# Ternary layers of the chains turn x instead of the scaled input, the first attention projects its values through scaled weights, and the engine queues are ordered with other durations

### What is the reference?

```python
x = x + 0.5 * L0_ffn(layernorm(x))     # sigmoid(xr Wr) * (relu(xk Wk)^2 Wv), xr, xk mix each token with the one before
x = x + L0_attn(layernorm(x))          # one head of 128: softmax(q k / sqrt(8)) v, projected, plus bias
x = x + 0.5 * L0_ffn(layernorm(x))
x = x + 0.5 * L1_ffn(layernorm(x))     # ternary weights
x = x + L1_attn(layernorm(x))          # 16 heads of 64, position table added to the keys
x = x + 0.5 * L1_ffn(layernorm(x))
# ternary weights: delta = 0.7 * mean(|w|); 1 where w > delta, -1 where w < -delta, else 0; times alpha
# layernorm(x) = (x - mean) / sqrt(var + 1e-5), without weights
```

### What does the change do?

In the ternary layer of the chains, TensorE turns x itself, while VectorE takes its statistics. The mean is taken off the weights instead: every output's row of ternary weights has its mean subtracted when the weights are prepared, and the deviation is applied in the update, which is two operations, one for each half of the tokens. In the first attention, the probabilities are no longer turned: the product of the probabilities (as they are) with the projection's weights, scaled per row by the reciprocal of the denominator, comes out turned, and one product of it with the values gives the projected output. The scaling of the weights is two operations of VectorE per sequence, each right after its half of the exponentials. The planner has one hop for each engine in place of one for all, other durations for nearly every step, and other starts, ranks, leads and filler constants; three pieces of the split of the second attention's weights are on VectorE in place of four. The final ternary layer, in the loop, still normalises first, and its weights are the new ones. The pairs' instructions are the same, only their place in the queues can move.

```diff
 
-STARTS = (0.77, 4.65, 6.38, 8.64)
-FIRST_WEIGHTS, LOADED = 4.3, (8.0, 9.0, 22.0, 18.5, 8.0)
-HOP, CHAIN, PLACED = 0.467, 0.404, 0.503
-LEAD, SLACK = (1.61, 0.25, 0.0, 0.18, 2.33, 0.92, 1.67, 0.02, 0.11), 0.257
-RANK = (-1, -1, 3, 1, 6, 8, -1, 24, -1)
+STARTS = (2.29, 6.72, 6.44, 7.51)
+FIRST_WEIGHTS, LOADED = 6.5, (8.0, 9.0, 22.0, 18.5, 8.0)
+HOPS_IN = (0.29, 0.13, 0.03, 0.68, 2.15)
+LEAD, SLACK = (0.11, 0.25, 0.0, 0.0, 0.57, 0.72, 0.31, 0.48, 0.61), 0.199
+RANK = (-1, -1, -1, 2, 3, 2, -1, 2, 1)
 NEVER = 1e6
-DVE_PIECES = (0, 1, 2, 3)
+DVE_PIECES = (1, 3, 5)
 NORM, UPDATE = "dve", "dve"
...
-        xA, v0, orow = tile(0, 1), tile(2, 1), tile(3, 1)
-        prob, probT = tile(4, 2), tile(6, 2)
+        xA, v0, shares = tile(0, 1), tile(2, 1), tile(3, 1)
+        prob, mixed = tile(4, 2), tile(6, 2)
...
 
-        def tern_w_pe(pe):
+        def tern_sum_pe(pe):
             pe.wait_ge(u["attn0_w_ready"], 2)
-            pe.wait_ge(u["tern_w_loaded"], 16 * 2)
-            pe.transpose(banks[TERN_BANK][:, 0:P], w_raw[:, TW, :], ident[:, :]).then_inc(u["tern_wT_ready"], 1)
             pe.wait_ge(u["tern_abs"], 1)
             pe.matmul(banks[TERN_BANK][:, P:P + 1], ones[:, :], tern[:, 0:1], start=True, stop=True
                       ).then_inc(u["tern_sum"], 1)
@@ -300,14 +298,22 @@
                 dve.wait_ge(u["tern_chain"], count[0])
 
             dve.wait_ge(u["tern_sum"], 1)
-            dve.wait_ge(u["tern_wT_ready"], 1)
             chained(dve.tensor_scalar(tern[:, 1:2], at[:, P:P + 1], 1.0 / (C * C), 0.7, ALU.mult, ALU.mult))
             chained(dve.tensor_scalar(tern[:, 2:3], tern[:, 1:2], -1.0, None, ALU.mult))
-            chained(dve.tensor_scalar(tern_neg[:, :], at[:, 0:P], tern[:, 2:3], None, ALU.is_lt))
-            chained(dve.scalar_tensor_tensor(out=wT[:, TW, :], in0=at[:, 0:P], scalar=tern[:, 1:2],
+            chained(dve.tensor_scalar(tern_neg[:, :], w_raw[:, TW, :], tern[:, 2:3], None, ALU.is_lt))
+            chained(dve.scalar_tensor_tensor(out=tern_w[:, :], in0=w_raw[:, TW, :], scalar=tern[:, 1:2],
                                              in1=tern_neg[:, :], op0=ALU.is_gt, op1=ALU.subtract))
-            dve.tensor_scalar(wT[:, TW, :], wT[:, TW, :], alpha_b[:, 0:1], 0.5, ALU.mult,
-                              ALU.mult).then_inc(u["tern_w_ready"], 1)
+            chained(dve.tensor_reduce(tern[:, 3:4], tern_w[:, :], AX_X, ALU.add))
+            chained(dve.tensor_scalar(tern[:, 2:3], tern[:, 3:4], -1.0 / C, None, ALU.mult))
+            chained(dve.tensor_scalar(tern_w[:, :], tern_w[:, :], tern[:, 2:3], alpha_b[:, 0:1], ALU.add, ALU.mult))
+
+        def tern_turn_pe(pe):
+            pe.wait_ge(u["tern_chain"], 7)
+            pe.transpose(banks[TERN_BANK][:, 0:P], tern_w[:, :], ident[:, :]).then_inc(u["tern_wT_ready"], 1)
+
+        def tern_turned_act(act):
+            act.wait_ge(u["tern_wT_ready"], 1)
+            act.activation(wT[:, TW, :], banks[TERN_BANK][:, 0:P], ACT.Copy, scale=0.5).then_inc(u["tern_w_ready"], 1)
 
         def late_setup_pool(pool):
...
         LN = "stats moments var_ready rstd xn_ready t_ready"
-        LN_PLAN = (("dve", "stats", 0.4), ("dve", "moments", 0.15), ("pool", "deviation", 0.96),
-                   (NORM, "normalise", 1.15 if NORM == "pool" else 0.6), ("pe", "turn", 0.22))
-        BIAS_PLAN = (("pool", "bias", 0.7, SIDE),)
+        LN_PLAN = (("dve", "stats", 0.57), ("dve", "moments", 0.34), ("pool", "deviation", 1.05),
+                   (NORM, "normalise", 1.6 if NORM == "pool" else 0.72), ("pe", "turn", 0.22))
...
             PLAN = LN_PLAN + BIAS_PLAN + (
-                ("act", "turned", 0.27), ("pe", "queries", 0.43), ("pe", "values", 0.43, SIDE), ("act", "queries", 0.27),
-                ("act", "values", 0.27, SIDE), ("pe", "scores", 0.85), ("dve", "maxima", 0.6), ("act", "exp", 0.9),
-                ("pe", "turn probs", 0.43), ("act", "turned probs", 0.48), ("dve", "denominators", 0.1, SIDE),
-                ("pe", "weigh", 0.85), ("act", "divide", 0.32), ("pe", "project", 0.43), ("dve", "update", 0.34))
+                ("act", "turned", 0.38), ("pe", "queries", 0.43), ("pe", "values", 0.45, SIDE), ("act", "queries", 0.38),
+                ("act", "values", 0.38, SIDE), ("pe", "scores", 0.85), ("dve", "maxima", 0.69), ("act", "exp 0", 0.68),
+                ("dve", "share 0", 0.52, SIDE), ("act", "exp 1", 0.68), ("dve", "share 1", 0.52), ("pe", "mix", 0.9),
+                ("act", "mixed", 0.59), ("pe", "weigh", 0.86), ("dve", "update", 0.42))
 
             def pe(eng, step, s):
                 A, B = CHAIN_BANKS[s][at]
...
                     mm.then_inc(q["s_ready"], 1)
-                elif step == "turn probs":
+                elif step == "mix":
+
                     eng.wait_ge(q["v_copied"], s + 1)
+                    if shared(s, at):
+                        eng.wait_ge(q["exp_ready"], J * (s + 1))
                     for j in range(J):
-                        eng.wait_ge(q["exp_ready"], J * (s + 1) if shared(s, at) else J * s + j + 1)
+                        eng.wait_ge(q["share_ready"], J * s + j + 1)
                         for c in range(J):
-                            mm = eng.transpose(halves(A, S)[:, c, j * P:(j + 1) * P],
-                                               prob[:, s, j * S + c * P:j * S + (c + 1) * P], ident[:, :])
-                    mm.then_inc(q["pT_ready"], 1)
+                            mm = eng.matmul(halves(A, S)[:, c, j * P:(j + 1) * P],
+                                            prob[:, s, j * S + c * P:j * S + (c + 1) * P],
+                                            shares[:, s, j * C:(j + 1) * C], start=True, stop=True)
+                    mm.then_inc(q["mix_ready"], 1)
                 elif step == "weigh":
-                    eng.wait_ge(q["pT_copied"], s + 1)
-                    for j in range(J):
-                        for c in range(J):
-                            mm = eng.matmul(two(bank_b(s, at))[:, j, :], probT[:, s, c * S + j * P:c * S + (j + 1) * P],
-                                            v0[:, s, c * P:(c + 1) * P], start=(c == 0), stop=(c == J - 1))
-                    mm.then_inc(q["o_ready"], 1)
-                elif step == "project":
-
-
-                    eng.wait_ge(q["o_copied"], J * (s + 1))
-                    for j in range(J):
-                        mm = eng.matmul(two(bank_b(s, at))[:, j, :], orow[:, s, j * C:(j + 1) * C], wT[:, WP, :],
-                                        start=True, stop=True)
+                    eng.wait_ge(q["mixed"], s + 1)
+                    for c in range(J):
+                        mm = eng.matmul(bank_b(s, at), v0[:, s, c * P:(c + 1) * P], mixed[:, s, c * S:(c + 1) * S],
+                                        start=(c == 0), stop=(c == J - 1))
                     mm.then_inc(q["y_ready"], 1)
 
             def act(eng, step, s):
...
                     eng.copy(v0[:, s, :], bank_a(s, at)).then_inc(q["v_copied"], 1)
-                elif step == "exp":
+                elif step in ("exp 0", "exp 1"):
+                    j = int(step[-1])
                     eng.wait_ge(q["max_ready"], s + 1)
-                    for j in range(J):
-                        eng.activation(prob[:, s, j * S:(j + 1) * S], halves(B, S)[:, j, :], ACT.Exp,
-                                       bias=nmax0[:, s, j:j + 1],
-                                       accum_out=den0[:, s, j:j + 1]).then_inc(q["exp_ready"], 1)
-                elif step == "turned probs":
-                    eng.wait_ge(q["pT_ready"], s + 1)
-                    eng.copy(probT[:, s, :], banks[A][:, :]).then_inc(q["pT_copied"], 1)
-                elif step == "divide":
-                    eng.wait_ge(q["den_ready"], s + 1)
-                    eng.wait_ge(q["o_ready"], s + 1)
-                    for j in range(J):
-                        eng.activation(two(orow[:, s, :])[:, j], two(bank_b(s, at))[:, j], ACT.Copy,
-                                       scale=rden0[:, s, j:j + 1]).then_inc(q["o_copied"], 1)
+                    eng.activation(prob[:, s, j * S:(j + 1) * S], halves(B, S)[:, j, :], ACT.Exp,
+                                   bias=nmax0[:, s, j:j + 1], accum_out=den0[:, s, j:j + 1]).then_inc(q["exp_ready"], 1)
+                elif step == "mixed":
+                    eng.wait_ge(q["mix_ready"], s + 1)
+                    eng.copy(mixed[:, s, :], banks[A][:, :]).then_inc(q["mixed"], 1)
 
             def dve(eng, step, s):
                 if step == "stats":
...
                                       negate=True).then_inc(q["max_ready"], 1)
-                elif step == "denominators":
-                    eng.wait_ge(q["exp_ready"], J * (s + 1))
-                    eng.reciprocal(rden0[:, s, :], den0[:, s, :]).then_inc(q["den_ready"], 1)
+                elif step in ("share 0", "share 1"):
+                    j = int(step[-1])
+                    eng.wait_ge(q["exp_ready"], J * s + j + 1)
```

(95 more changed lines are left out.)

22 lines of the change are left out of this document (12 added, 10 removed).

### Where does the old version spend its time?

One profiled execution on the slowest core, in us unless ns is written; L12 is line 12 of the kernel. 1 busy time (PEld: TensorE's weight loads), 2 busy tenths in 40 slices (PEclk: granted clock), 3 DMA queues, 4 the chain that ended last, 5 costly groups with the idle time before them and its releaser, 6 DMA issues.

```text
span 241.4 us, 6841 instructions; the slowest of 8 cores (239.9 to 241.4 us)
## 1 busy us (share of the span) xinstructions
PE 228.9 (95%) x1798; PEld 216.0 (89%) x1798; DVE 160.4 (66%) x429; ACT 151.2 (63%) x354; POOL 89.4 (37%) x143
## 2 busy tenths in 40 slices
PE   6899999898899999999999999999999999999983
PEld 6688798778789999999999999999999999999972
DVE  4667478679998875869757766665876666654131
ACT  5355782589885778686657787763887786334200
POOL 3474247646765322345323323322333322220002
PEclk9799999999999999999999999999999999999999
DMA  4871000013221312111320222221032321100000
GB/s 123 185 231 46 1 3 1 1 46 87 58 57 40 74 44 51 44 47 44 72 63 18 65 53 68 70 68 44 5 87 48 90 67 44 47 2 0 25 0 22
DMA packets 13771, 12.91 MB, mean 53 GB/s; under 512 B 1646, under 2 KB 13608, under 8 KB 13608
## 3 DMA queue, kind: packets, MB, share of 16 engines
q1 hardware_dynamic: 13588, 12.42, 20.9%
q10 hardware_dynamic: 148, 0.07, 0.1%
HBM read 3.49 MB, written 0.52 MB: 17 GB/s over the span
## 4 chain that ended last, share of the span: by engine, by line
PE 87%; issue 4%; ACT 3%; POOL 2%; DVE 2%; POOLq 0%; DVEq 0%; ACTq 0%
PE bank L1116 24%; PE bank L1100 7%; PE bank L1101 6%; PE bank L1079 6%; PE bank L1122 6%; PE bank L1172 3%; PE bank L1061 3%; PE bank L1062 3%; PE bank L1063 3%; PE bank L1034 2%; PE bank L409 2%; PE bank L457 2%; PE bank L451 2%; PE bank L458 2%; PE bank L463 2%
## 5 line engine op out<-in xcount | busy, mean ns | idle before, releaser
L1351 POOL TENSOR_TENSOR qk_parts<-k_sum,qk_parts 64x256 fp32r<-64x256 f32 x64 | 46.7, 730 | 72.8 <-ACT qk_parts L1256 67.6
L1116 PE MATMUL bank<-v,p 128*128 128x96 f32 x512 | 64.7, 274 | 0.1
L1116 PEld LDWEIGHTS bank<-v,p 128*128 128x128 f32 x512 | 61.5, 191 | 1.7 <-issue 0.9
L1283 DVE TENSOR_REDUCE nm<-bank 128x2 f32<-128x512 f32 x64 | 44.0, 688 | 24.5 <-PE bank L1079 24.0
L1218 ACT ACTIVATE p<-bank 128x512 f32<-128x512 f32 x64 | 35.8, 595 | 19.3 <-PE bank L1101 18.4
L1100 PE MATMUL bank<-qk_parts 128*128 128x256 f32 x128 | 34.4, 298 | 0.1
L1264 ACT ACTIVATE qk_parts<-bank,bqkv 64x256 fp32r<-64x256 f32 x64 | 30.0, 469 | 5.1 <-PE bank L1063 2.9
L1101 PE MATMUL bank<-qk_parts 128*128 128x256 f32 x128 | 32.3, 281 | 0.0
L1322 DVE SCALAR_TENSOR_TENSOR qk_parts<-bank,bqkv,qk_parts 64x256 fp32r<-64x256 f32 x64 | 30.6, 479 | 1.7 <-ACT qk_parts L1264 0.6
L1079 PE MATMUL bank<-qk_parts 128*128 128x256 f32 x128 | 28.9, 307 | 0.1
L1256 ACT CAST qk_parts<-k_sum 64x256 fp32r<-64x256 f32 x64 | 25.9, 404 | 2.6 <-DVE k_sum L1335 1.1
(11 more groups left out here) (137 smaller groups left out, 416.7 us busy)
## 6 DMA issues: line engine op xcount, KB each, us to landing
qk_parts<-qk_parts SPq DMA_DIRECT2D x64, 128.0 KB, 2.5
outputs<-in_L_attn_W_qkv SPq DMA_DIRECT2D x1, 1536.0 KB, 12.7
qk_parts<-m_rows SPq DMA_DIRECT2D x64, 1.0 KB
wout<-in_L_attn_W_out SPq DMA_DIRECT2D x1, 512.0 KB
out<-x SPq DMA_DIRECT2D x4, 128.0 KB, 1.9
x<-in_x SPq DMA_DIRECT2D x1, 384.0 KB, 5.3
w_raw<-in_L_attn_w_qkv SPq DMA_DIRECT2D x1, 192.0 KB, 4.4
x<-in_x SPq DMA_DIRECT2D x1, 128.0 KB, 2.1
```

What stands on the lines that cost most here:

```text
L1116: mm = eng.matmul(o_pair()[:, par, j, :], p1[:, t.slot, par, c, j * P:(j + 1) * P], v1[:, c, 2 * t.pr + par, :], start=(c == 0), stop=(c = ...
L1283: eng.tensor_reduce(nm1[:, t.slot, par * J:(par + 1) * J], halves(MAX_BANK, S), AX_X, ALU.max, negate=True).then_inc(q["max_ready"], 1)
L1351: eng.tensor_tensor(k_parts[r, par, t.pr, :], k_sum[r, t.slot, :], k_ones[r, par, t.pr, :].bitcast(F32), ALU.subtract).then_inc(q["k_lo_re ...
```

### How fast was the old version?

| | before |
|---|---|
| median of 3 runs | 244.3 us (243.93 to 248.45) |
| the profiled execution's own time | 244.05 us |
| span of its slowest core | 241.4 us |
| TensorE busy in the span | 228.9 us (95%) |
| VectorE, ScalarE, GpSimd busy | 160.4, 151.2, 89.4 us |
| spans of the 8 cores | 239.9 to 241.4 us |

### Did it help?

Slower: a run takes 1.5% more time than it did.

The changed kernel takes 248.62 us (median of 4 runs, 248.42 to 249.73), against 244.91 us for the kernel before in the same comparison. The ratio is 1.0153, with a 95% interval of 1.0108 to 1.0197: 3.7 us slower, where 3 us faster was forecast. The profiled execution took 248.42 us, and the span of its slowest core is 246.7 us (244.8 to 246.7 over the eight cores, 239.9 to 241.4 before).

The account below looks back on a forecast made before the run. TensorE was taken to bound the kernel from 72 to 230 us; about a third of 10.3 us of earlier idle time and filler, 3 us, would come back: 244.3 - 3 = 241.3 us, range 238.0 to 244.0.

Parts of the forecast that it names:

- the change touches nothing from 72 to 230 us: Stretch where TensorE is busy 157.69 of 158.00 us: claimed untouched, so the change could win only by an earlier start.
- the shortened steps: Ternary layer and first attention before the pairs: claimed on the path to the pairs' start, near 3 and 0.7 us less.
- the layers gain 3 us per chain: Ternary layer: normalise, turn, copy and projection leave its serial path, the update becomes two operations; near 3 us per batch.
- a third of the 10.3 us of idle time and filler: TensorE, 12 to 72 us: idle 0.48 and 3.53 us plus 6.3 us of filler; about a third, 3 us, expected back.
- the first attention gains 0.7 us: First attention: loses a projection and a division (two of 364 ns), gains one weight scaling like a 401 ns normalise.
- the strongest way to the slower side: New queue order puts a late batch's step before the first pairs' work; filling stalls 8 us beyond savings, 252 us; slower: 0.04.
- the 2% that was given 0.74: Whole kernel: the chance that its time stays within 2% of the kernel before was put at 0.74.

### Why was the prediction wrong: the new order of the queues costs more than the new layers win?

**The outcome and its main cause.** The forecast was 241.3 us, 3 us faster; measured was 248.6 us against 244.9, 3.7 us slower (ratio 1.0153, interval 1.0108 to 1.0197). The main cause is the order in which the new planner constants put the engines' queues. With the old layers and the new planner the kernel took 252.2 us, 7.1 us above the kernel before (ratio 1.0289); with the new layers in the queues of before it took 246.3 us (ratio 1.0044), so by the two ratios 1.1 of the 1.53% go with the new queues and their filler. The loss lies in two places. From pair 12 to pair 30 the pairs run in 92.2 us in place of 90.0, and that is shown to be the pairs' order. Ahead of pair 12 another 3.5 us are lost, and there the new layers alone, in the old queues, lose 3.2 us too. No kernel tried with the new planner's order, or with the new layers, was faster than the kernel before.

**That the change touches nothing from 72 to 230 us.** This is the step that failed first. The pairs' instructions are the same, but the program that plans the chains' order plans theirs too, from the constants that changed, and it moved. Between 120 and 180 us, where there are almost only pairs, the three kernels with a new order of the pairs recorded 495 to 498 matmuls on their slowest cores, and all four kernels that held the old order, whatever their layers and chains, 508 to 511 (509 before the change). From pair 12 to pair 30 it is 92.2 us in place of 90.0, or 2.5% of the pace. With only the pairs' order put back, that stretch took 89.8 us again and the changed kernel 247.2 us, 1.4 us less. A busy TensorE (157.69 of 158.00 us before, 156.25 after) was taken as proof that the stretch could not become slower. The busy time stays near full with 45 matmul records fewer (1,317 to 1,272); the weight loads' busy time, 153.00 us before and 149.00 after, does not hide it.

**That the shortened steps lie on the path by which the chains end and the pairs begin.** The path was named, but not who is served on it. The forecast took the chains to come out as before, only sooner. The new constants (a lead of 0.11 in place of 1.61 for chain 0, other ranks) serve the chains more evenly: chain 0 ended at 52.2 us in place of 45.6, chain 3 at 102.5 in place of 113.9. Nor do the pairs wait for chain 0 alone: the first scores wait for chain 1's last layer and for the first attention of all four chains, and the first exponential came 1.2 us late where chain 0 was 6.6 us late. With the old layers and only the chains in the new order, the kernel took 250.9 us, 5.5 us more than before, part of it by a lower clock; with the new layers the same step, from 246.3 us to 247.2, is 0.5% of the time (ratios 1.0044 and 1.0095, whose intervals overlap).

**That the layers gain 3 us per chain, and the kernel a third of the 10.3 us of idle time and filler.** Nothing of the 10.3 us came back: the filler kept its 57 transposes, and TensorE's idle time rose from 0.48 to 0.70 us between 12 and 36 us and from 3.53 to 4.05 us between 36 and 72. The gain of the layers shows only beside the new order: 252.2 to 248.6 us with the pairs in a new order, 250.9 to 247.2 with them in the old one (here the intervals overlap), 1.2 to 1.4% each time. A part of that is clock: both kernels with the old layers fell to 0.91 or 0.95 on four and on seven of their cores between 48 and 84 us, and the changed kernel kept 1.00 on all (with the pairs in the old order it fell to 0.95 on five). In the queues of before, the new layers won nothing: 246.3 us, ratio 1.0044 (1.0011 to 1.0077). Chain 0 made its ternary update about 1.3 us sooner (40.2 in place of 41.5 us). But its next deviation stood in GpSimd's queue behind another chain's and a filling of a tile, and began at 43.1 in place of 43.3 us, so the chain ended at 45.4 in place of 45.6 us. Chain 1 made its ternary update 4.6 us sooner (55.4 in place of 60.0 us), and its high part still came 3.2 us later (69.7 in place of 66.5 us). A queue that was ordered for late steps gave nothing to early ones.

**That the first attention gains 0.7 us.** The sum counted durations and left out whom the new step waits for. Before, the turned probabilities needed only ScalarE; now they need VectorE's scalings, on the engine that was busy 30.24 of 36 us from 36 to 72 us. With the layers alone in the old queues, TensorE waited 3.0 us in four places for these scalings. From its row maxima to its update, the attention took 0.4 and 0.1 us less in chains 0 and 1, and 0.8 and 2.6 us more in chains 2 and 3 (the last was 1.5 us more on a core whose clock did not fall). Chain 3's attention ended 3.2 us late, at 67.3 us, and chain 1's last layer, the first exponential and pair 12 were each 3.2 us late as well. That these scalings make the whole delay is likely, and was not isolated. In the changed kernel, whose planner knew these steps' new durations, the profile shows no such wait.

**What held.** The durations of TensorE's new products were as expected: 0.87 us for the last product of the first attention. That the new queue order was the strongest way to the slower side was right in kind only. It was to hold up the filling of the pairs, at 252 us, with a chance of 0.04. Measured was a smaller loss, of which 2.2 us lie in the full loop, where nothing was expected. The 1.5% also lies within the 2% that was given 0.74, but for a gain; that is luck. As much of the diff changes what orders the queues, this way should have been a main case.

**What stays open.** Which wait of the pairs' new order makes the 2.2 us of the loop was not isolated. The turn of the maxima stands too near to its reduction (idle 7 times, 1.8 us), but moving it one place later cost 12 us (260.4 us), so it is no wait that can be had for nothing. The longest of the waits, of the weight loads for the product of probabilities and values (2.8 us in ten places from 72 to 230 us, 0.9 us in four before), was not tried. Ahead of pair 12 the share of the layers and that of the order are not told apart for the change itself. Nor was it tried whether the hops, the durations or the ranks do the harm; each of them changes every queue at once.

### What carries over to other kernels?

Where a program orders the queues from planned durations, every change of a step or a constant is a change of all queues: forecast it with a spread for the order itself (here the kernels with other orders or layers were 0.4% to 8.3% slower, with nearly the same instructions), and not only as the sum of the steps' durations. Hold the order fixed to learn what a new step is worth, and plan anew only then. In a loop that looks full, count the records in a fixed window on all cores or read the weight loads' busy time: here the matmuls' busy time did not move (60.00 and 59.95 us of 60) when the pace fell by 2.5%.

### What did the runs show of the hardware?

The granted clock fell behind idle time that an order left. In the kernel with the old layers and the new planner, five of eight cores had a mean of 0.91 between 48 and 84 us. On the slowest, in windows of 2 us:

```profile
66.00:68.00 2.00, 0.93 (x6) 0.73 (x6) 1.97 (x8) 1.59 (x4) 1.74 (x4) 1.00 0.00 0
68.00:70.00 2.00, 1.21 (x7) 0.70 (x5) 1.94 (x4) 0.82 (x3) 1.63 (x3) 0.87 0.06 13
70.00:72.00 2.00, 1.73 (x9) 1.66 (x8) 1.37 (x4) 1.36 (x4) 1.05 (x2) 0.50 0.32 75
72.00:74.00 2.00, 2.00 (x11) 1.92 (x11) 1.23 (x3) 0.85 (x2) 0.77 (x2) 0.50 0.77 180
...
76.00:78.00 2.00, 2.00 (x18) 2.00 (x18) 1.27 (x5) 1.47 (x4) 1.27 (x3) 0.92 0.00 0
```

TensorE was busy 0.93 and 1.21 of 2 us, then the clock stood at 0.50 (1.2 GHz) from 70 to 76 us, and a full window held 11 records, where the window at 0.92 held 18. The mean of a long stretch doesn't tell of this: TensorE was busy 31.93 of 36 us there between 48 and 84 us, and 32.05 us in the kernel before with the pairs in the new order, which kept 1.00. The changed kernel, with 32.33 us, kept 1.00 on every core in that stretch: its loss is not the clock.

Between 120 and 226 us the turn of the maxima never started sooner than 0.145 us after the recorded end of VectorE's reduction, in the kernel before, in the changed one and in the experiments; the plan has 0.03 us for that hop. That a better hop would have given a better order was not tried.
